# Second layer's end of a tile: who reads the product from PSUM, and joins tile by tile

**Profiler page.** The page is one execution under the profiler, slowest core; times in us unless marked ns, Lnnn a source line. Parts: engine busy times, 40 slices in busy tenths (PEclk is TensorE's granted clock), DMA queues, the critical chain, the costliest instruction groups (busy, mean ns, idle before and its releaser), DMA issues.

```text
span 871.1 us, 13786 instructions
## 1 busy us (share of the span) xinstructions
PE 737.0 (85%) x5069; PEld 452.2 (52%) x5069; DVE 712.7 (82%) x1429; ACT 655.1 (75%) x915; POOL 73.4 (8%) x68
## 2 busy tenths in 40 slices
PE   4499878997989878998789988899789987899685
PEld 3233575335843468335763267534684347733475
DVE  2689877989589886998779986898859988699666
ACT  2589488975889668995789838896588966899275
POOL 0201200012001020012000120010200102001000
PEclk9799999999899999999999998999899998999778
DMA  7814360245304271063601644043620528005100
GB/s 253 193 32 80 73 146 14 55 103 118 77 13 103 56 164 37 6 134 69 149 13 33 126 92 103 13 84 75 139 55 13 110 49 187 19 11 100 25 1 25
DMA packets 37907, 68.53 MB, mean 79 GB/s; under 512 B 6096, under 2 KB 23504, under 8 KB 37840
## 3 DMA queue, kind: packets, MB, share of 16 engines
q1 hardware_dynamic: 31216, 46.48, 22.6%
q0 software_dynamic: 5760, 20.97, 12.9%
q10 hardware_dynamic: 864, 0.20, 0.1%
HBM read 8.92 MB, written 4.19 MB: 15 GB/s over the span
## 4 chain that ended last, share of the span: by engine, by line
DVE 36%; PE 30%; ACT 19%; DMA 6%; issue 6%; SPq 3%; DVEq 0%; ACTq 0%; POOLq 0%
DVE p_sb L738 11%; ACT p_sb L435 7%; DVE e_sb L738 5%; PE ps_u L657 5%; PE ps L540 5%; ACT p_sb L429 5%; DMA acc<-u_sb 5%; PE ps_rest L572 4%; PE ps_u L560 4%; PE ps L597 3%; PE ps L645 3%; DVE u_sb L730 3%; DVE stats L770 2%; SPq L261 2%; DVE halves L782 2%
## 5 line engine op out<-in xcount | busy, mean ns | idle before, releaser
L738 DVE SCALAR_TENSOR_TENSOR p_sb<-p_sb,clip_t 128x1024 f32<-128x1024 f32 x184 | 214.8, 1215 | 3.2 <-ACT p_sb L394 3.2
L394 ACT ACTIVATE p_sb<-ps 128x1024 f32<-128x1024 f32 x184 | 179.3, 1030 | 7.5 <-PE ps L540 7.5
L540 PE MATMUL ps<-q_st,k_st 128*128 128x512 f32 x512 | 162.0, 431 | 21.8 <-ACT p_sb L394 8.9
L540 PEld LDWEIGHTS ps<-q_st,k_st 128*128 128x128 f32 x512 | 85.8, 191 | 130.5 <-ACT p_sb L394 79.2
L657 PE MATMUL ps_u<-u_sb,p_sb 128*128 128x128 f32 x1024 | 130.9, 284 | 0.0
L560 PE MATMUL ps_u<-p_sb,v_sb 128*32 128x512 f32 x736 | 122.4, 597 | 7.0 <-DVE u_sb L730 7.0
L657 PEld LDWEIGHTS ps_u<-u_sb,p_sb 128*128 128x128 f32 x1024 | 126.3, 200 | 0.6
L572 PE MATMUL ps_rest<-p_sb,ones 128*32 128x512 f32 x736 | 122.6, 598 | 2.6 <-DVE p_sb L738 2.6
L645 PE MATMUL ps<-ident,p_sb 128*128 128x128 f32 x512 | 75.1, 293 | 42.0 <-ACT p_sb L435 42.0
L429 ACT ACTIVATE p_sb<-p_sb,sd_col 128x1024 f32<-128x1024 f32 x64 | 74.3, 1161 | 33.8 <-DVE row_max L841 33.8
L738 DVE SCALAR_TENSOR_TENSOR e_sb<-e_sb,clip_t 128x1024 f32<-128x1024 f32 x72 | 86.2, 1231 | 10.2 <-ACT e_sb L394 10.2
(11 more groups left out here) (102 smaller groups left out, 870.9 us busy)
## 6 DMA issues: line engine op xcount, KB each, us to landing
acc<-u_sb POOLq DMA_DIRECT2D x40, 512.0 KB, 4.5
q_st<-u_sb SPq DMA_DIRECT2D x128, 128.0 KB, 2.4
k_st<-u_sb SPq DMA_DIRECT2D x128, 128.0 KB, 2.4
x_sb<-in_x SPq DMA_DIRECT2D x8, 512.0 KB, 6.8
out_dram<-u_sb SPq DMA_DIRECT2D x16, 256.0 KB, 4.1
u_sb<-in_adj SPq DMA_DIRECT2D x4, 512.0 KB, 8.9
p_sb<-in_adj SPq DMA_DIRECT2D x4, 512.0 KB, 10.2
xT<-in_L_gnn_Wq SPq DMA_DIRECT2D x1, 64.0 KB, 4.3
```

What stands on the lines that cost most here:

```text
L394: act.activation(slot(g), ps[g % 2][:], ACT.Exp, scale=SCALE).then_inc(exp_ready, 1)
L540: mm = pe.matmul(ps[g % 2][:, s], k_st[:, h, j * P:(j + 1) * P], q_st[:, h, s], start=True, stop=True)
L738: dve.scalar_tensor_tensor(out=slot(g), in0=slot(g), scalar=LO, in1=clip_t[:, j, :], op0=ALU.max, op1=ALU.min).then_inc(probs_ready, 1)
```

**Timings so far.**

- median of 3 runs: 872.54 us
- the profiled execution: 872.91 us, span 871.1 us, granted TensorE clock 0.950
- PE (TensorE matmul) busy: 737.0 us, 85%
- DVE (VectorE) busy: 712.7 us, 82%
- ACT (ScalarE) busy: 655.1 us, 75%
- POOL (GpSimd) busy: 73.4 us, 8%
- chain that ended last: DVE 36%, PE 30%, ACT 19%, DMA 6%, issue 6%
- 244 to 262 us, 18 us: busy: PE 15.99, DVE 17.44, ACT 16.61 us

**Task.**

```
def layer0(h):                       # 4 heads of 32
    s = clip(q @ k.T / sqrt(32), -10, 10); s = where(adj == 0, -10, s)
    o = softmax(s) @ v @ Wo.T + bo + h
    return layernorm(o) * gamma + beta
def layer1(h):
    Wh = h @ W
    e = leaky_relu(Wh @ a[:D] + (Wh @ a[D:]).T, 0.2)
    return elu(softmax(where(adj > 0, e, -inf)) @ Wh)
x = layernorm(x + layer0(x))
x = layernorm(x + layer1(x))         # output
```

**Patch.** ScalarE takes only the exponential of the scaled product. VectorE takes min(exp, 1) - 1, then reads the product from PSUM, scales it and takes the maximum, and signals the read with a semaphore of its own, `h_read`; a third instruction adds the input. It does this for one tile at a time: tiles 0 to 4 in the loop, 5 behind its last copy, 6 and 7 in the next batch's first layer. TensorE waits for `h_read` where it waited for `elu_ready`.

```diff
@@ -230,6 +230,7 @@
         h_ps = sem("h_ps")
         inv_ready = sem("inv_ready")
         elu_ready = sem("elu_ready")
+        h_read = sem("h_read")
         out_ready = sem("out_ready")
         out_stored = sem("out_stored")
 
@@ -239,7 +240,7 @@
         SUMMED = NT - 3
 
         TAIL_ACT = {4: ("elu", 6), 7: ("elu", 7), 15: ("rstd", 1)}
-        TAIL_DVE = {2: ("den", 7), 6: ("join", 2), 8: ("join", 3), 10: ("stats", 1), 12: ("variance", 1),
+        TAIL_DVE = {2: ("den", 7), 6: ("join", 6), 8: ("join", 7), 10: ("stats", 1), 12: ("variance", 1),
                     17: ("out", 1)}
 
         block = ctx.enter_context(nc.Block())
@@ -457,9 +458,8 @@
                     b = slice(n * P, (n + 1) * P)
                     act.wait_ge(inv_ready, i * NT + n + 1)
                     act.wait_ge(h_ps, i * NT + n + 1)
-                    act.activation(h_exp[:, b], h_block(n), ACT.Exp, scale=den_inv[:, n:n + 1])
-                    act.activation(h1[:, b], h_block(n), ACT.Identity, bias=one_col[:],
-                                   scale=den_inv[:, n:n + 1]).then_inc(elu_ready, 1)
+                    act.activation(h_exp[:, b], h_block(n), ACT.Exp, scale=den_inv[:, n:n + 1]
+                                   ).then_inc(elu_ready, 1)
                 elif step == "rstd":
                     rstd_of(i * 4 + 3 + n, slice(n * NT // 2, (n + 1) * NT // 2))
 
@@ -553,7 +553,7 @@
                         pe.wait_ge(v_ready, i + 1)
                         if tail:
 
-                            pe.wait_ge(elu_ready, i * NT)
+                            pe.wait_ge(h_read, i * NT)
                     s = slice(half * HALF, (half + 1) * HALF)
                     for h in range(HEADS):
                         d = slice(h * DH, (h + 1) * DH)
@@ -652,7 +652,7 @@
                     if t == 0:
                         pe.wait_ge(wh_ready, i + 1)
                     elif t >= 2:
-                        pe.wait_ge(elu_ready, i * NT + t - 1)
+                        pe.wait_ge(h_read, i * NT + t - 1)
                     for c in range(NT):
                         mm = pe.matmul(h_block(t), t_slot(t)[:, c * P:(c + 1) * P],
                                        wh[:, c * P:(c + 1) * P], start=(c == 0), stop=(c == NT - 1))
@@ -855,17 +855,18 @@
                         dve.reciprocal(den_inv[:, n:n + 1], den[:, n:n + 1]).then_inc(inv_ready, 1)
                     elif step == "join":
 
-                        b = slice(n * 2 * P, (n + 1) * 2 * P)
-                        dve.wait_ge(elu_ready, i * NT + 2 * n + 2)
-                        chain(dve.scalar_tensor_tensor(out=h1[:, b], in0=h_exp[:, b], scalar=1.0,
-                                                       in1=h1[:, b], op0=ALU.min, op1=ALU.max))
-                        for t in (2 * n, 2 * n + 1):
-                            ins = dve.scalar_tensor_tensor(
-                                out=tiles(h1)[:, t, :], in0=z0[:, t, :], scalar=rstd_x[:, t, :],
-                                in1=tiles(h1)[:, t, :], op0=ALU.mult, op1=ALU.add)
-                        joined[n] = mark(ins)
+                        b = slice(n * P, (n + 1) * P)
+                        dve.wait_ge(elu_ready, i * NT + n + 1)
+                        chain(dve.tensor_scalar(h1[:, b], h_exp[:, b], 1.0, -1.0, ALU.min, ALU.add))
+                        dve.scalar_tensor_tensor(out=h1[:, b], in0=h_block(n), scalar=den_inv[:, n:n + 1],
+                                                 in1=h1[:, b], op0=ALU.mult, op1=ALU.max
+                                                 ).then_inc(h_read, 1)
+                        dve.wait_ge(h_read, i * NT + n + 1)
+                        joined[n] = mark(dve.scalar_tensor_tensor(
+                            out=h1[:, b], in0=z0[:, n, :], scalar=rstd_x[:, n, :], in1=h1[:, b],
+                            op0=ALU.mult, op1=ALU.add))
                     elif step == "stats":
-                        need(joined[2 * n + 1])
+                        need(joined[4 * n + 3])
                         joined["stats"] = mark(take_stats(tiles(h1), HALF_TILES[n]))
                     elif step == "variance":
                         need(joined["stats"])
@@ -896,9 +897,10 @@
                         save_pT(t - 1)
                     else:
                         scale_wh()
-                    if t in (5, 7):
-                        end("join", (t - 5) // 2)
+                    if t >= 3:
+                        end("join", t - 3)
                 save_pT(NT - 1)
+                end("join", NT - 3)
                 end("stats", 0)
                 end("variance", 0)
                 end("out", 0)
```

**Effect.** The kernel now needs 1.9% more time.

The kernel after takes 890.03 us (median of 4 runs, 887.65 to 890.82), that before 873.02 us; the ratio is 1.0189, with a 95% interval of 1.0153 to 1.0226. The change makes the kernel slower by 17 us. Of the launches reported further on, one of the kernel before (881.24 us) and one of the last experiment's kernel (2429.85 us) were slow ones and stand in no ratio. The profiled execution of after took 887.65 us, with a span of 885.9 us and a granted clock of 0.929.

A forecast was written before the change was run, and what follows sets the result against it. It took ScalarE to set the loop before, VectorE to be fullest after, and TensorE's seven stalls behind the loop to decide: 2.3 us kept less 0.4, 7 x 1.9 = 13 us, giving 885 us, range 873 to 893.

The forecast's parts named there:

- the late read: Behind the loop: VectorE's read of tile 7, in the last join behind clip 8, ends at about 257.6.
- the longer stand: At the first product with the values: TensorE, in order, stands about 2.9 us longer, seven times.
- TensorE's next wait: Behind the new wait: 0.66 us at 267.32, then both engines busy; about 2.3 us of each stall stays.
- ScalarE's relief: In the loop: scaling taken off ScalarE gains an estimated 0.3 us a tile, about 1.5 us a batch.
- the sixth join: Now ahead of the statistics that the next batch's first exponential waits for: about 0.5 us more.
- The lag: In the loop: VectorE, with 4 us more a batch, becomes the fullest engine and falls behind by perhaps 0.9 us.
- net for loop and spare backlog: Net gain in the loop and spare backlog: some 0.4 us taken off the 2.3 us of each stall.
- strongest case against itself: VectorE's backlog of clips hides the stall, loop gains some 1 us in eight batches: 864 us; faster by over 0.2%: 0.13.

The follow-up runs named there:

- the last experiment's kernel: ScalarE's second, scaled read put back in every tile, against the kernel with tile 7 joined early: 878.53 us, ratio to before 1.0059.

**Why the forecast held as a number, and which of its steps did not.**

**The main cause.** The change lets TensorE's first product with the values wait for VectorE's read of tile 7, which stands behind clip 8 of the next batch's first layer, the ninth, where it used to wait for ScalarE's. The prediction named this. It is shown from both sides: with the wait alone added to the kernel before, and no work changed, the time went from 873.58 to 893.58 us; with the change kept and only the joins moved, that of tile 7 two clips forward and that of tile 6 one, it was 867.86 us instead of 890.03. The wait grew to 3.45 us in each of seven batches, and the stretch that holds it from 9.5 to 12.7 us, 22.4 us in all. The Trainium skill, PSUM — Partial Sum Buffer, section "Engine vs sequencer instructions", says that matmuls start and complete in program order; the trace agrees: the scores of the first layer's pieces 10 and 11 stood behind the late products, and ScalarE waited 4.89 us for them.

**The size of the wait.** The prediction took the late read to end at about 257.6 in the second batch of the trace before, 12.4 us behind the end of the last tile's product there (245.17), from where the join began before and the length of its dependent instructions. Measured were 12.56 us (245.02 to 257.58), and 0.15 us more until TensorE started, so that the 2.9 us a batch for the longer stand became 3.2. This step held. That the two moments read alike, 257.6 and 257.58, is luck: the batches of the two traces begin at other times and their loops differ in length.

**What is won back later.** The prediction held that only TensorE's next wait, 0.66 us, would be recovered from each new one, since both engines were busy without a gap in the 6 us that it looked at behind it. This step failed in two ways that in part cancel. First, the slack was larger: further on in the same layer TensorE waited for VectorE twice more, 0.36 and 0.48 us, and the three waits, 1.50 us, were all gone after the change. Where the clock held, the rest of the layer took 41.03 us instead of 42.54, 1.5 us back. Second, in five of seven batches TensorE came out of its 3.45 us of idleness at half clock (granted clock 0.53 over 3.37 us), its first products took 1.07 us instead of 0.63, and that cost 1.5 us or more again: 42.55 to 43.10 us. The forecast left the clock out; before the change it was 1.00 throughout this stage. From the last tile's product to the next output projection, a batch whose clock held lost 1.7 us and one whose clock fell 3.2 to 3.8 us, where the prediction charged 2.3 for all. Over seven batches the stretch behind the wait gave back 2.2 us, against the 4.6 us that 0.66 us a batch would make; at 41.03 us in all seven it would have given back 10.5, so by this estimate some 8 us of the loss are the lower clock's. The Trainium skill, TensorE: Matmul & The Clock Gate, section "What's actually happening", has 1.2 GHz for an idle and 2.4 GHz for a busy engine; by that rule, the trace agrees with the half clock behind the waits in five batches, and two batches with the same wait stayed at full clock.

**The loop.** The prediction gave ScalarE's relief 1.5 us a batch and let VectorE eat nearly all of it: it was to fall 0.9 us behind, and the sixth join was to hold up the next batch by another 0.5 us. The relief was mis-sized a little: at full clock the first batch's loop took 27.45 us before, 26.19 with tile 7 joined early, and 27.45 again when ScalarE's second read was put back into that kernel, so the relief is 1.26 us. The lag was wrong. VectorE did not fall behind: a join cost it 0.90 us, not 1.0, and at the last copy of the batch it still waited 1.54 us, where it had waited 1.58. The sixth join did put the next batch's first exponential and first clip about 0.9 us later (the clip 0.76 us behind the last product's end, where it had been 0.15 us ahead of it), but by the join of tile 7 only 0.25 us of that was left, since the clip after it had waited 0.49 us anyway. With the old end for tiles 6 and 7 (ScalarE reads the product twice and TensorE waits for ScalarE) and everything else as in the change, the kernel took 863.47 us against 873.58 before: about 10 us gained, where the prediction's net for loop and spare backlog was 0.4 us in each of seven batches, 2.8 us.

**The sum.** The prediction charged each of the seven waits 1.9 us, 13 us in all, for 885. Measured were 17 us by the medians and 14.8 us by the spans: the wait 22.4, less 2.2 behind it, less 6.8 in the loop, and 1.4 in the other stretches (1.9 between projection and loop, 0.8 at the end, less 1.3 at the start). The loop's 6.8 hang on the clock that its batches happened to get; 1.26 us in each of eight batches would be 10. The forecast came near by luck: a loss that was put too small stood beside a gain that was put too small.

**The other side.** The prediction's strongest case against itself, that VectorE's backlog of clips would hide the wait, did not happen: VectorE ran dry and waited 2.16 us for TensorE. The end named for that case, 864 us, is close to the 863.47 us measured with the old end for tiles 6 and 7, but there the wait was removed and not hidden.

**What to carry to other kernels.**

When an engine takes over a read that frees a buffer, look at where that read stands in its program and who waits for the buffer; the work may be cheaper and the release still later. Here the same instructions took 890 or 868 us, by whether the freeing read stood two clips later or earlier. To say how much of a wait is won back, follow the stage to its end: 6 us of it showed no gap here, and two more waits lay behind them. And a new wait on TensorE is to be priced with the slower clock that may follow it, not only with its length.

**What the runs showed of the hardware.**

- TensorE's first products behind a wait ran at half clock after 3.45 us of idleness in five of seven batches (the change), after 3.05 us in six of seven (the wait alone), and after 1.2 us in none of seven (tile 7 joined early). Why two waits of 3.45 us and one of 3.05 us passed without it stays open.
- In the loop the granted clock changes from batch to batch and moves its length more than the change did: before, 27.45 us at 1.00 (three of eight batches), 29.1 to 29.4 at 0.94, 29.8 to 30.3 at 0.89; after, 25.72 in the last batch at 1.00, 28.0 to 28.4 at 0.94, 28.8 and 28.95 at 0.88. At equal clock the gain is 1.1 to 1.3 us (at 1.00 by the kernel with tile 7 joined early, 26.19 us); since before had three batches at full clock and after one, the sum shows only 6.8 us in eight. With nothing changed but the wait, five loops ran at 1.00 (27.46 us), and the sum was 5.4 us shorter than before.
- A VectorE instruction of 128x128 that reads PSUM took 0.35 us, the same as one that reads SBUF only (0.35 us; mean of 64 each in the trace of after), so the move of the read cost VectorE the number of its instructions and not their source.
